# Top-32 attention in a one-core kernel: two heads at once on 32-row tiles, masked in place, checked together, unrolled

### What is the reference?

```
q = heads(x @ Wq); k = heads(ctx @ Wk)            # 4 heads of 32
s = (q @ k.T) / sqrt(32), masked by vision_mask   # (4, 4 heads, 256, 4096)
s = where(s >= 32nd largest of its row, s, -inf)
p = softmax(s).mean over the heads
out = p @ ctx
```

### What does the change do?

A unit is now two heads of one query block (16 units). Keys and queries stay in their 32 rows, so two score products with 32 rows each stand one after the other on different rows of the array and write different PSUM banks; the mask product has 32 rows too. Scores of a unit lie in one of three slots, s[:, u % 3, head, :]. Masking writes back into the scores, in four pieces of 1024 columns for each head, A and then B, without threshold steps between them; these now stand between candidates. One check serves both heads. GpSimd adds B to A piece by piece, as soon as the pieces are masked; in an odd unit it first adds the sum of the unit before it (`joined`). All batches are unrolled.

```diff
-        s = st.sb("s", [P, SLOTS, S2])
-        e = st.sb("e", [P, 2, S2])
-        mix = st.sb("mix", [P, 2, S2])
+        s = st.sb("s", [P, 3, 2, S2])
+        e = st.sb("e", [P, 3, HALF])
...
# GpSimd
-                        if i % FH:
-                            pool.wait_ge(masked, b * R + i + 1 + BEHIND)
-                            pool.wait_ge(added, b * ADDS + n + BEHIND)
...
-                                ins = nc.gpsimd.tensor_tensor(mix[:, i // FH, cols], mix[:, i // FH, cols],
-                                                              e[:, i % 2, cols], ALU.add)
+                def add(u, c):
+                    pool.wait_ge(masked, 4 * u + c + 1)
+                    if c < 2 * DVE_B:
+                        pool.wait_ge(b_split, 2 * DVE_B * u + c + 1)
...
+                    sa = slot(u, 0)[:, quarter(c)]
+                    nc.gpsimd.tensor_tensor(sa, sa, slot(u, 1)[:, quarter(c)], ALU.add).then_inc(added, 1)
...
+                for u in range(UNITS):
+                    if u % 2:
+                        for c in range(4):
+                            pool.wait_ge(masked, 4 * u + c + 1)
+                            sa = slot(u, 0)[:, quarter(c)]
+                            nc.gpsimd.tensor_tensor(sa, sa, slot(u - 1, 0)[:, quarter(c)], ALU.add).then_inc(joined, 1)
+                        pool.wait_ge(joined, 4 * (u // 2) + 4)
+                    pool.wait_ge(sound, u + 1)
...
+                    for c in range(0 if DVE_B else 2, 4):
+                        add(u, c)
# TensorE
-                            nc.tensor.matmul(out, this[:], hide[:, cols], start=True, stop=False)
-                            ins = nc.tensor.matmul(out, qz[:, h, q * P:(q + 1) * P], kT[:, cols],
-                                                   start=False, stop=True)
+                        for x in range(2):
+                            h = H4[2 * p + x]
+                            nc.tensor.matmul(work[:, r % 2, x, :], pick[h, n, :], hide[h, :], start=True, stop=False)
+                        for x in range(2):
+                            h = H4[2 * p + x]
+                            ins = nc.tensor.matmul(work[:, r % 2, x, :], qT[h, q * P:(q + 1) * P],
+                                                   kT[h, n * BANK:(n + 1) * BANK], start=False, stop=True)
# VectorE, the check: this step goes, counts of both heads are summed instead
-                    elif k == 2:
-                        ins = nc.vector.scalar_tensor_tensor(out=fail[:, 0:1], in0=reach[:], scalar=K_TOP + 0.5,
-                                                             in1=eighth[:], op0=ALU.is_ge, op1=ALU.max)
+                    if k == 2:
+                        ins = v.tensor_reduce(total[:, 0:1], reach[:], X, ALU.add)
# VectorE, masking
-                    for k in range(PIECES):
-                        if after and k < LINKS - 1:
-                            threshold(*after, k)
...
-                        ins = nc.vector.scalar_tensor_tensor(out=out[:, cols], in0=s[:, i % SLOTS, cols],
-                                                             scalar=top[:, i % 2, K_TOP - 1:K_TOP],
-                                                             in1=e[:, i % 2, cols], op0=ALU.is_ge, op1=ALU.mult)
+                def mask(u, c):
...
+                    dve.wait_ge(e_ready, 4 * u + c // 2 + 1)
+                    sa = slot(u, 0)[:, quarter(c)]
+                    v.scalar_tensor_tensor(out=sa, in0=sa, scalar=top[:, u % 2, 0, K_TOP - 1:K_TOP],
+                                           in1=e_quarter(u, 0, c), op0=ALU.is_ge, op1=ALU.mult).then_inc(masked, 1)
...
+                    for c in range(4):
+                        mask(u, c)
...
+                    for c in range(2 * DVE_B):
+                        mask_b(u, c)
# ScalarE, order at a batch's last unit
+                    elif w % FH == FH - 1:
+                        queries(w // FH + 1)
+                        keys(w // FH + 1, 0)
...
+                        exponentials(w, 0)
+                        for n in range(2, KR):
+                            keys(w // FH + 1, n)
+                        fetch(w + 1, range(SC))
...
+                    exponentials(w, 1)
```

More of the change, by code:

```diff
@@ L257, in topk_attention_stage @@
         ROUNDS = K_TOP // 8
[L258 to L262, removed]
-        RING, PIECE = 4, BANK // 2
-        PN = S2 // PIECE
+        UNITS, GROUPS = B * FH, B * TPB
+        SC, KR = KC_N, KC_N // 2
+        RING, PIECE = 4, BANK // 2
+        PPR = 2 * BANK // PIECE
+        HALF, QUART = S2 // 2, S2 // 4
+        TU = KC_N
+        DVE_B = 2
+        H4 = [slice(32 * h, 32 * h + 32) for h in range(FH)]
         ctxc = st.sb("ctxc", [VP, RING, VC, PIECE])
@@ L298, in topk_attention_stage @@
[L298 to L303, removed]
+        ctx_landed, ctx_used, k_used = st.sem("ctx_landed"), st.sem("ctx_used"), st.sem("k_used")
+        passed, general = st.sem("passed"), st.sem("general")
@@ L314, in topk_attention_stage, with e_half, slot, quarter @@
+        def e_half(u, x, half):
+            return e[:, (4 * u + 2 * x + half) % 3, :]
+        def slot(u, x):
+            return s[:, u % 3, x, :]
+        def quarter(c):
+            return slice(c * QUART, (c + 1) * QUART)
+        def e_quarter(u, x, c):
+            return e_half(u, x, c // 2)[:, c % 2 * QUART:(c % 2 + 1) * QUART]
         with nc.Block() as block:
@@ L319, in _ @@
                 sp.dma_start(textm[:], a["text_mask"]).then_inc(landed, 16)
[L320 to L324, removed]
+                for b in range(B):
+                    for j in range(S2 // PIECE):
+                        n = b * (S2 // PIECE) + j
+                        if n >= RING:
+                            sp.wait_ge(k_used, n - RING + 1)
                         sp.dma_start(ctxc[:, j % RING, :, :], a["ctxT"][b, :, :, j * PIECE:(j + 1) * PIECE]
                                      ).then_inc(piece_landed[j % RING], 16)
-                    sp.wait_ge(ctx_used, b + 1)
+                    if b >= 1:
+                        sp.wait_ge(ctx_used, b)
                     sp.dma_start(ctx[:], a["ctx_768"][b].rearrange("(g p) d -> p g d", p=P)).then_inc(ctx_landed, 16)
@@ L331, in _ @@
             def _(pool):
[L332 to L336, removed]
[L337 to L345 removed]
+                for h in range(FH):
+                    pool.dma_start(hide[H4[h], :], a["vision_mask"].rearrange("b (c k) -> (b c) k", k=BANK)
+                                   ).then_inc(seen_landed, 16)
@@ new lines, in _, with keep, weigh @@
+                GQ = 4 - 2 * DVE_B
+                def keep(u, n):
+                    pool.wait_ge(e_ready, 4 * u + 2 + (4 - GQ + n) // 2 + 1)
+                    sb = slot(u, 1)[:, quarter(4 - GQ + n)]
+                    nc.gpsimd.tensor_scalar(sb, sb, top[:, u % 2, 1, K_TOP - 1:K_TOP], None, ALU.is_ge
+                                            ).then_inc(b_kept, 1)
+                def weigh(u, n):
+                    pool.wait_ge(b_kept, GQ * u + n + 1)
+                    sb = slot(u, 1)[:, quarter(4 - GQ + n)]
+                    nc.gpsimd.tensor_tensor(sb, sb, e_quarter(u, 1, 4 - GQ + n), ALU.mult).then_inc(b_masked, 1)
@@ new lines, in add @@
+                def add(u, c):
+                    pool.wait_ge(masked, 4 * u + c + 1)
+                    if c < 2 * DVE_B:
+                        pool.wait_ge(b_split, 2 * DVE_B * u + c + 1)
+                    else:
+                        pool.wait_ge(b_masked, GQ * u + c - 2 * DVE_B + 1)
+                    sa = slot(u, 0)[:, quarter(c)]
[8 more added lines that the diff above has]
+                    pool.wait_ge(sound, u + 1)
+                    if GQ:
+                        keep(u, 0)
+                        for n in range(1, GQ):
+                            keep(u, n)
+                            weigh(u, n - 1)
+                            if not DVE_B and n >= 2:
+                                add(u, n - 2)
+                        weigh(u, GQ - 1)
+                    for c in range(0 if DVE_B else 2, 4):
+                        add(u, c)
+                    pool.wait_ge(added, 4 * u + 4)
@@ L355, in project, with keys @@
                                                start=(c == 0), stop=(c == DC - 1))
                     ins.then_inc(q_ready, 1)
[L357 to L361, removed]
+                def keys(b, n):
+                    r = key_round(b, n)
+                    if r >= 2:
+                        pe.wait_ge(w_free, r - 1)
+                    for i in range(PPR):
+                        j = n * PPR + i
+                        pe.wait_ge(piece_landed[j % RING], (b * (S2 // PIECE) // RING + j // RING + 1) * 16)
@@ L382, in attend, with scores @@
[L382 to L385, removed]
+                        ins.then_inc(k_used, 1)
+                    pe.wait_ge(k_used, b * (S2 // PIECE) + (n + 1) * PPR)
+                    pe.sem_inc(w_ready, 1)
+                def scores(u, rounds):
```

(242 more changed lines are left out.)

298 lines of the change are left out of this document (93 added, 205 removed).

### What does the profiler show before the change?

How to read it: one execution, slowest core, us unless ns; L and a number is a source line. 1 busy time by engine, 2 the same in 40 slices (tenths; PEclk the granted TensorE clock), 3 DMA queues, 4 the chain that set the end, 5 groups by cost and what they waited for, 6 DMA issues and landing times. The chain is left out here.

```text
span 3241.1 us, 61502 instructions
## 1 busy us (share of the span) xinstructions
PE 2644.1 (82%) x24642; PEld 1700.0 (52%) x24642; DVE 1641.2 (51%) x3696; ACT 1045.5 (32%) x1271; POOL 864.1 (27%) x482
## 2 busy tenths in 40 slices
PE   6889989743266688586999999999999589998588
PEld 3243434331242465244677667667765447777356
DVE  4988888945642244213454454454452444454442
ACT  3555555520311122112433443343343123333111
POOL 0333333420000010001655566566666100000000
PEclk9899989976577889798999999999999689999789
DMA  3001010101001000003001001001000200000342
GB/s 105 1 30 49 30 50 28 40 3 28 0 13 33 21 21 2 28 0 74 1 13 29 2 8 34 2 1 40 2 1 1 80 0 3 3 3 3 158 174 112
DMA packets 63284, 99.53 MB, mean 31 GB/s; under 512 B 8163, under 2 KB 48758, under 8 KB 58664
## 3 DMA queue, kind: packets, MB, share of 16 engines
q1 hardware_dynamic: 62988, 95.77, 9.4%
q0 software_dynamic: 32, 0.03, 0.0%
HBM read 94.71 MB, written 1.05 MB: 30 GB/s over the span
## 5 line engine op out<-in xcount | busy, mean ns | idle before, releaser
L1730 POOL TENSOR_TENSOR ctx_total<-ctx_total,ctx_pT 128x1024 f32<-128x1024 f32 x240 | 564.9, 2354 | 350.1 <-ACT ctx_pT L1927 348.2
L1893 DVE TENSOR_REDUCE ctx_tops<-ctx_sc 128x1 f32<-128x512 f32 x512 | 329.4, 686 | 273.9 <-PE ctx_sc L1818 269.6
L1927 ACT ACTIVATE ctx_pT<-ctx_work 128x1024 f32<-128x1024 f32 x256 | 262.2, 1024 | 541.4 <-PE ctx_work L1777 535.6
L343 POOL TENSOR_TENSOR topk_mix<-topk_mix,topk_e 128x1024 f32<-128x1024 f32 x96 | 223.4, 2357 | 434.4 <-DVE topk_e L546 434.4
L378 PE MATMUL topk_work<-topk_kT,topk_qz 128*128 128x512 f32 x512 | 312.8, 695 | 0.0
L1749 PE MATMUL ctx_acc<-ctx_pT,ctx_v 128*64 128x256 f32 x2048 | 277.5, 392 | 1.2 <-DVE ctx_o_all L1881 1.1
L1777 PE MATMUL ctx_work<-ctx_qT,ctx_kT 64*128 64x256 f32 x2048 | 264.5, 378 | 0.0
L452 DVE MAX8 topk_cand<-topk_s 128x8 f32<-128x128 f32 x1024 | 218.8, 275 | 60.9 <-ACT topk_s L600 59.5
L1777 PEld LDWEIGHTS ctx_work<-ctx_qT,ctx_kT 64*128 64x128 f32 x2048 | 197.0, 189 | 34.1
L1805 PEld LDWEIGHTS ctx_proj<-ctx_wv,ctx_ctxR 64*128 64x128 f32 x3072 | 191.1, 189 | 19.6 <-DVE ctx_v L1905 13.1
L1805 PE MATMUL ctx_proj<-ctx_wv,ctx_ctxR 64*128 64x128 f32 x3072 | 195.5, 274 | 7.0 <-DVE ctx_v L1905 4.8
(11 more groups left out here) (611 smaller groups left out, 4324.9 us busy)
## 6 DMA issues: line engine op xcount, KB each, us to landing
moe_w<-in_moe_w_dram SPq DMA_DIRECT2D x32, 1024.0 KB, 7.8
topk_ctxc<-in_ctxT_dram SPq DMA_DIRECT2D x64, 192.0 KB, 2.8
topk_ctx<-in_ctx_dram SPq DMA_DIRECT2D x4, 3072.0 KB, 12.6
ctx_ctxR<-in_ctxT_dram SPq DMA_DIRECT2D x64, 192.0 KB, 3.6
mlp_w<-in_L_xattn_W_dram SPq DMA_DIRECT2D x2, 1024.0 KB
branches_vw<-in_lat_ws_dram SPq DMA_DIRECT2D x1, 1536.0 KB, 6.7
branches_v<-in_lat_ww_dram SPq DMA_DIRECT2D x1, 1536.0 KB, 14.3
keep_x<-in_x_dram SPq DMA_DIRECT2D x1, 1024.0 KB, 5.3
```

The costliest lines, as they stand in the source:

```text
L343: ins = nc.gpsimd.tensor_tensor(mix[:, i // FH, cols], mix[:, i // FH, cols], e[:, i % 2, cols], ALU.add)
L1730: ins = nc.gpsimd.tensor_tensor(sums, sums, p, ALU.add)
L1893: nc.vector.tensor_reduce(tops[:, k, w // TPB:w // TPB + 1], sc[:, (2 * w + e) % 3, :], X, ALU.max).then_inc(max_free, 1)
L1927: nc.scalar.activation(pT[:, s % PS].rearrange("p e j t -> p e (j t)"), work[:], ACT.Exp).then_inc(p_ready, 1)
```

### How long did it take before?

| | |
|---|---|
| time, median of 3 runs | 3256.73 us (3250.46 to 3256.9) |
| profiled execution | 3243.06 us, span 3241.1 us |
| PE busy in the span | 2644.1 us (82%) |
| DVE (VectorE) busy | 1641.2 us (51%) |
| ACT (ScalarE) busy | 1045.5 us (32%) |
| POOL (GpSimd) busy | 864.1 us (27%) |
| L378, score products (PE) | 312.8 us, x512 |
| L452, candidates (DVE) | 218.8 us, x1024 |
| L546, masking of heads 1 to 3 (DVE) | 143.5 us, x192 |
| L343, sum of the heads (POOL) | 223.4 us, x96 |

### Faster or slower?

The kernel now needs 1.3% more time.

The kernel after takes 3295.28 us (median of 4 runs, 3279.52 to 3304.55) against 3253.6 us before (3250.09 to 3256.9): a ratio of 1.0128, 95% interval 1.0097 to 1.0159, 42 us slower. Its profiled execution took 3303.07 us, span 3301.2. The first product of the next stage began at 751.6 us, before at 700.5: the top-32 stage carries 51 us of the 60 us between the two profiled spans. (The profiled execution of before, 3243 us, was a quick one, so these two are further apart than the medians.)

A forecast was written before the change was run, and what follows sets the result against it. VectorE's own program was taken to bound the top-32 stage: 35 to 45 us gained, against 150 us of held masking, less where masking waits anyway, about 90 us longer; likeliest 3345 us, 80% range 3205 to 3400.

The forecast's parts named there:

- VectorE's own program would set the stage: Top-32 stage: TensorE stops being a limit; VectorE, with no fewer candidates and thresholds, sets the time.
- An undisturbed unit: Top-32 stage: a unit without holding takes 31 to 32 us, where a pair of tiles took about 35 us.
- the half that the forecast had TensorE lose at most: Top-32 stage: TensorE loses up to half of its score products, some 10 us of a pair.
- a short check step lasting 1.96 us: Old kernel's check: its one-column scalar_tensor_tensor ended with a GpSimd add, so two-SBUF-operand VectorE operations wait for adds.
- the drawn-out last tile: Old stage's end, heads 1 to 3: last 16 masking pieces took 15.4 us, 3.6 more, so masks were held.
- the two engines would alternate: Masking against GpSimd adds: if alternating, an odd unit is held about six times, an even one twice.
- the size of the net loss: Top-32 stage: holding, less the gain and where masking waits anyway, makes it longer by about 90 us.
- 150 us of holding: Masking beside adds: held 19 us a pair of units, 150 us over eight pairs.
- holding that falls into waiting: Top-32 stage: holding costs less where masking waits anyway; the prediction gave this no separate size.
- The gain before contention: Top-32 stage: savings in check, masking and pieced end, less three batch ends, net 35 to 45 us.
- The check's step: Top-32 check: the one-column scalar_tensor_tensor, mean 1226 ns over 30, goes and saves about 32 us.
- The batch ends: Three batch ends: the second exponential stands behind eight copies, costing 8 us each.

### Why the prediction had the cause but twice the size

The main cause of the measured outcome: the change starts GpSimd's adds in the middle of VectorE's masking, and a masking operation, with two tensor operands in SBUF, is held until the running add ends, and where masking pieces stand back to back an add is held by the piece in its turn. The 128 masking pieces took 277 us where undisturbed ones took 156; with the adds moved behind the masking and nothing else, the kernel took 3228.0 us instead of 3295.3, 27 us less than before the change instead of 42 more; and with only the adds started early in the kernel before, that kernel went from 3254.8 to 3343.0 us. That it is the second tensor operand, a small step of the old kernel's check shows: it took 1.96 us beside the adds with two tensor operands and 0.20 us beside the same adds when the second became its scalar. The Trainium skill, SBUF — State Buffer, section "SBUF: two separate sides", says that whichever of a GpSimd operation and a VectorE operation with two SBUF inputs starts first keeps the shared ports for the whole instruction, where the GpSimd operation reads SBUF too. The trace agrees: a piece of 1.28 us took 3.38 us beside adds of 2.35 us.

Point by point:

- That TensorE would stop being a limit and VectorE's own program would set the stage: right but for the batch ends. TensorE's busy time in the stage, from 60 us on, fell from 543 to 434 us. An undisturbed unit was put at 31 to 32 us; with the adds moved behind the masking, units within a batch followed each other in 31.7 to 35.7 us, the shortest with almost no wait in them. At the full granted clock the products of two heads for 512 columns followed each other every 1.07 us (start 267.90 and 268.97), where one head had taken 1.37 before (606.67 and 608.04), so two heads 2.74. The Trainium skill, TensorE: Matmul & The Clock Gate, section "Part 3: Packing small matmuls — row/col tiling", says that small products on different rows of the array can run at the same time; the trace agrees, with 1.07 us for 2.74, more than the half that the forecast had TensorE lose at most. What the prediction did not look at: the less busy engine was granted 0.64 of its clock in the stage instead of 0.92, and at the lower level the same pair took 2.14 us (202.41 and 204.55), and the eight copies at that batch's end came just as far apart.
- That a short check step lasting 1.96 us, and the drawn-out last tile, show masks held by adds, and that the two engines would alternate: right. In the even unit looked at two of eight pieces were held, as forecast. Over all, 121 us at about 2.1 us each are some 58 pieces, where 64 were forecast: in the odd units six were held, as forecast, but only four in each of the three at a batch's end, where head B's masking came so late that the first four adds were over.
- **The step that failed: the size of the net loss, "about 90 us" for the stage.** The sum was 150 us of holding, less 40 for the gain, which leaves about 20 for holding that falls into waiting. The term that was mis-sized most is the 150: measured, the holding was 121 us, for there were 58 held pieces instead of 64 and each was held for 2.1 us, not for an add's whole 2.35 (why it is less, no run shows). As forecast, not all of it lay on the path: leaving the adds out gave 95 us, so some 26 us were waited for anyway, and VectorE then stood 20 us longer for ScalarE's exponentials (55.7 us against 35.2). Merely moving the adds gave 67 us; VectorE stood there for 62.2 us, and ScalarE's copies waited 41 us for the later adds to free their buffer.
- The gain before contention, forecast at 35 to 45 us: 52 us with the adds left out, which flatters it as the kernel before has adds too, and 27 with the adds merely moved. No run gives the gain by itself. The sum was near, its terms not all. The check's step was put at 32 us; changed alone in the kernel before it gave 8 us, for TensorE and the copies were nearly as close to the limit there: of 34 us, 28 turned into waits and 7 into held masking. What it gives where TensorE has been relieved was not measured alone.
- The batch ends, forecast at 8 us each: VectorE stood there for 35.2 us in three waits, 12 each, and with the adds left out for 17 each (13.4, 14.0 and 23.6 us). Taking those exponentials earlier removed the waits and gave 20 us (3275.2 us).
- The net: a forecast of 88 us more, 42 measured. That is 95 us for the adds where they now stand (150 less 20 had been forecast), less 52 us for all the rest (40 had been forecast). Of the 46 us by which the net was too large, some 29 are the holding, 6 the part of it that was waited for anyway, and 12 the gain. The net is the difference of two larger terms, so a first term too large by a third and a second too small by a quarter doubled it. The direction was not luck: moving the adds away and starting them early in the kernel before both bear it out.

Left open: after the stage, in code that the change does not touch, the profiled execution of after took 2550 us and that of before 2541; with the adds moved it was 2556. No run tells what these 9 to 15 us are; the kernel before with only its adds started early, 2551 us there, has them too, and single executions of after differ by 25 us.

### What carries over to other kernels?

Before handing work from VectorE to GpSimd, or starting it earlier, look at which VectorE operations will run beside it: here those with two tensor operands in SBUF waited for each running add to end, and in places the add for them, while those with one operand did not (the candidates took 279 ns on average with the adds and 278 with none). So place the GpSimd work beside operations with one operand. Giving a semaphore for each quarter lets the adds start sooner but puts the two engines into the same stretch; here starting them at the end of the unit's masking was worth 67 us. And holding that is summed up from rows can be more than it costs, here 121 us against 95: take off what would have been waited for anyway, and find that with a run in which the other engine's work is left out.

### What did the runs show of the hardware that was not expected?

- Whether both sides pay depends on how the masking stands. Where pieces of 1024 columns followed each other directly, the adds took 3.06 and 3.22 us on average instead of 2.35, 72 us of GpSimd's time over 96 adds (295.8 against 223.4 us). Where pieces of 512 columns had small steps between them and each add waited for its two pieces, masking took 281.9 us instead of 143.5 and the adds still 2.36 us.
- A gain can be given back within the same instructions: with the exponentials earlier, 35.2 us of idle time went and masking got 12.5 us longer, with no change in its work.
- TensorE's granted clock was at its lower level (1.2 of 2.4 GHz) for long parts of a stage in which the engine was busy for 63% of the time: 0.64 on average, where 85% busy had gone with 0.92 before. At the one batch end looked at closely, copies came every 2.13 us at the pace of the products at that level, and VectorE waited behind them: an engine relieved of work was still waited for there, through ScalarE. What the lower clock costs in all, no run shows.
